# A first layer in 128x32 tiles instead of 128x64, in an attention kernel on eight cores

## The chip, the cores and the metric

The kernel runs on all 8 cores of one Trainium2 chip. Each core has TensorE (PE in the profile; its weight loads are PEld), VectorE (DVE), ScalarE (ACT), GpSimd (POOL) and SyncE (SP), 128 partitions of SBUF and PSUM, and 16 DMA engines. The cores share no data: each takes 256 of the 2,048 batch rows. The metric is the time on the device in microseconds (us) of the slowest core; lower is better.

## The reference

For each batch row there is a query of 128 numbers, and 200 keys of 128 numbers. A small network scores each key, a masked softmax makes weights of the 200 scores, and the output is the weighted sum of the keys:

```python
att_input = jnp.concatenate([q, keys, q - keys, q * keys], axis=-1)
h1 = jax.nn.relu(jnp.einsum('bsk,kh->bsh', att_input, W1) + b1)     # 512 -> 64
h2 = jax.nn.relu(jnp.einsum('bsh,hg->bsg', h1, W2) + b2)            # 64 -> 64
scores = (jnp.einsum('bsg,go->bso', h2, W3) + b3)[..., 0]           # 64 -> 1
scores = jnp.where(mask == 0, NEG_INF, scores)
weights = jax.nn.softmax(scores, axis=-1)
output = jnp.einsum('bs,bsd->bd', weights, keys)
```

All of it is in float32.

## The kernel before

The first layer is folded: for a fixed row the 512 inputs are linear in the key, so the kernel builds for each of its 256 rows a matrix `we` of 128x64 (VectorE L541, GpSimd L292) and multiplies it with the keys. The query's part goes into the bias `bias1`.

A core works in 16 chunks of 16 rows, and each chunk in two steps of 8 rows; there are 32 steps. The keys of a chunk are 1,600 KB, laid with the 128 key elements on the partitions, and lie in a ring of 7 buffers. SyncE issues them in order (L249); from the eighth chunk on it first waits until the chunk that held the buffer is summed.

In a step TensorE does this:

- layer 1 (L454), two groups of 4 rows: for each row a matmul with a 128x64 weight tile over 200 columns. Even rows go to PSUM partitions 0 to 63, odd ones to 64 to 127, so two tiles lie side by side in the array;
- in every odd step from the third on, layer 3 (L491) of a chunk: eight matmuls with 128x32 weight tiles, four side by side;
- a burst of "broadcasts" (L508): bf16 matmuls with 64x64 tiles that spread a row's softmax weights over all partitions;
- layer 2 of the step before (L466): 64x64 tiles over 400 columns;
- a second burst of broadcasts.

A float32 matmul of the program is two passes, each a weight load and a matmul in the trace; a bf16 one is one. So the 4 matmuls of a layer-1 group are 8 records, and the 8 of a step 16.

ScalarE applies bias and relu (L361, L371) and the exponentials (L380). VectorE takes the masked copy of the scores (L572), the maximum (L576), the reciprocal (L579), and for every row a multiply and sum of broadcast weights with the keys (L592), which gives the output. GpSimd splits the softmax weights into three bf16 parts (L302 to L313).

The order on each engine is the order in which the program is written; a plan made ahead (`PLAN`, `BANK`) says which broadcasts stand where and which PSUM bank they use. TensorE waits by semaphores for keys, weights, relus, free banks and the parts; each wait is an instruction of its own on its queue.

Of the kernel before, what the change touches and what calls it, by code (L numbers as in the profile page):

```python
# [18 lines left out]
B, S, D, H = 2048 // NCORES, 200, 128, 64  # L19
# [10 lines left out]
RING = 7  # L30
# [39 lines left out]
def l3_step(n):  # L70
    return 2 * n + 3
# [18 lines left out]
def units_at(t, place):  # L90
    return PLAN[2 * t + place] if 0 <= 2 * t + place < len(PLAN) else []
# [17 lines left out]
def summed_through(k):  # L109

    return 2 * (k + 1 - sum(x <= k for x in HELPED))
# [26 lines left out]
def build_program():  # L138
# [6 lines left out]
    with ExitStack() as ctx:  # L145
        def sb(name, shape, dt=F32):
            return ctx.enter_context(nc.sbuf_tensor(name, shape, dt))

        def ps(name):
            return ctx.enter_context(nc.psum_tensor(name, [P, 512], F32))  # L150
# [4 lines left out]
        ring = sb("ring", [P, RING, CB * S])  # L155
        we = sb("we", [P, B, H])
# [29 lines left out]
        ps_1 = [ps("ps_10"), ps("ps_11")]  # L186
# [42 lines left out]
        @block.sync  # L229
        def _(sp):  # L230

            def load_mask(part, n0, n1):
                for q in range(QUADS):
                    sp.dma_start(mask_sb[32 * q:32 * q + R4 * PARTS, n0:n1, :],
                                 mask[q * R4 * PARTS:(q + 1) * R4 * PARTS, n0:n1, :]).then_inc(mask_loaded[part], 16)

            sp.dma_start(par[:, 0:EARLY], params[:, 0:EARLY]).then_inc(early_loaded, 16)
            for i, (n, i0, i1) in enumerate(PIECES):
                sp.dma_start(ring[:, n, i0 * S:i1 * S], keys[n][:, i0 * S:i1 * S]).then_inc(first_keys[i], 16)
                if i == MASK_AFTER:  # L240
                    sp.wait_ge(mask_cleared, 1)
                    load_mask(0, 0, MASK_FIRST)
            for n in range(PIECES[-1][0] + 1, NCH):
                if n == RING - 1:
                    load_mask(1, MASK_FIRST, NCH)
                if n >= RING:

                    sp.wait_ge(rows_summed, CB * (n - RING + 1))
                sp.dma_start(ring[:, n % RING, :], keys[n]).then_inc(keys_loaded[n % RING], 16)  # L249
            for part in range(OUT_PARTS):  # L250
                rows = slice(part * B // OUT_PARTS, (part + 1) * B // OUT_PARTS)

                sp.wait_ge(rows_summed, summed_through(rows.stop // 2 - 1))
                if rows.stop == B:
                    sp.wait_ge(help_summed, 2 * len(HELPED))
                sp.dma_start(out[:, rows], out_t[:, rows]).then_inc(stored, 16)
            sp.wait_ge(stored, 16 * OUT_PARTS)
# [163 lines left out]
        @block.tensor  # L421
        def _(pe):
            pe.wait_ge(warm_ready, 1)
            for _ in range(WARM):
                pe.matmul(ps_b[0][:, :], warm[:, 0:P], warm[:, :], start=True, stop=True)
            pe.wait_ge(w1_ready, 2)
            for half in range(2):
                mm = pe.matmul(ps_2[0][half * H:(half + 1) * H, 0:B // 2], w_query[:, :], q_t[:, half:B:2],
                               start=True, stop=True)
            mm.then_inc(qw_done, 1)  # L430
            pe.wait_ge(params_loaded, 16)

            def layer1(t, j):
                k, n = 2 * t + j, t // 2
                i0 = 4 * k % CB
                if n <= PIECES[-1][0]:
                    for i, piece in enumerate(PIECES):
                        if piece[:2] == (n, i0):
                            pe.wait_ge(first_keys[i], 16)
                elif i0 == 0:  # L440

                    pe.wait_ge(keys_loaded[n % RING], 16 * (n // RING + (n % RING > PIECES[-1][0])))
                if 4 * k < WE_ROWS:
                    pe.wait_ge(we_rows, k + 1)
                elif 4 * k == WE_ROWS:
                    pe.wait_ge(we_slice, 1)
                if k >= 2:

                    pe.wait_ge(relu1_done, k - 1)
                for u in range(2):  # L450
                    for half in range(2):
                        r = 4 * k + 2 * u + half
                        i = r % CB
                        mm = pe.matmul(ps_1[k % 2][half * H:(half + 1) * H, u * S:(u + 1) * S], we[:, r, :],  # L454
                                       ring[:, n % RING, i * S:(i + 1) * S], start=True, stop=True)
                mm.then_inc(l1_done, 1)

            def layer2(t):

                pe.wait_ge(relu1_done, 2 * t + 2)  # L460
                for half in range(2):
                    if t >= 1:

                        pe.wait_ge(relu2_done, 2 * (t - 1) + half + 1)
                    for j in range(2):
                        mm = pe.matmul(ps_2[half][j * H:(j + 1) * H, 0:QT], w2[half * H:(half + 1) * H, :],  # L466
                                       h1[half * H:(half + 1) * H, t % 2, j, :], start=True, stop=True)
                    mm.then_inc(l2_done, 1)

            def free_bank(use, number):  # L470

                bank, former = BANK[use, number]
                if former and former[0] == "scores":
                    pe.wait_ge(masked, former[1] + 1)
                elif former and former[1] in HELPED:
                    pe.wait_ge(help_copied, HELPED.index(former[1]) + 1)
                elif former:
                    pe.wait_ge(rows_summed, summed_through(former[1]))
                elif bank == BANKS - 1:

                    pe.wait_ge(we_rows, WE_ROWS // 4)
                return ps_b[bank]

            def layer3(n):
                pe.wait_ge(relu2_done, 4 * (n + 1))
                if n == 0:
                    pe.wait_ge(w3_ready, 1)
                bank = free_bank("scores", n)
                for u in range(2):
                    for q in range(QUADS):  # L490
                        mm = pe.matmul(bank[32 * q:32 * (q + 1), 0:S], w3_sb[:, u, :],  # L491
                                       h2[:, n % 2, q // 2, q % 2, u * S:(u + 1) * S], start=u == 0, stop=u == 1)
                mm.then_inc(l3_done, 1)

            def broadcast(units):


                for k in units:
                    if k == 0:
                        pe.wait_ge(sel_ready, QUADS)  # L500
                    pe.wait_ge(parts_ready, UNITS[k][0] + 1)
                    free_bank("unit", k)
                for j in range(2):
                    for k in units:
                        n, u, q = UNITS[k]
                        pair = slice(64 * (q // 2), 64 * (q // 2 + 1))
                        for half in range(2):
                            mm = pe.matmul(ps_b[BANK["unit", k][0]][half * H:(half + 1) * H, j * SC:(j + 1) * SC],  # L508
                                           sel[pair, q % 2, 2 * u + j, :], parts[pair, n % 2, :],
                                           start=True, stop=True)  # L510
                        if j == 1:
                            mm.then_inc(bc_done, 1)

            for t in range(LAST_STEP):
                if t < NSTEP:
                    layer1(t, 0)
                    layer1(t, 1)
                for n in range(NCH):
                    if t == l3_step(n):
                        layer3(n)  # L520
                broadcast(units_at(t, 0))
                if 1 <= t <= NSTEP:
                    layer2(t - 1)
                broadcast(units_at(t, 1))
# [124 lines left out]
```

## Time and profile before

| | us |
|---|---|
| median of 3 runs | 147.84 |
| lowest and highest run | 144.44, 149.92 |
| profiled execution, its own time | 144.0 |
| its span on the slowest core (core 4) | 142.5 |
| spans of the 8 cores | 139.1 to 142.5 |
| VectorE busy | 126.5 |
| TensorE busy | 120.2 |
| ScalarE busy | 88.9 |
| GpSimd busy | 75.9 |

The span runs from the first to the last instruction on the slowest core; the execution's own time is 1.5 us longer. Busy times count an engine as busy while any of its instructions is. The profile also gives a chain of waits: it starts at the last instruction and goes back at each step to what released it, or to the instruction before it on the same engine. "issue" in it, and behind an idle time, means that the engine waited for nothing that the profile shows. The DMA queues are listed by kind; the queues of kind "instruction" bring the program's own code.

### The profile page before, as it was taken

What the parts mean: (1) busy time and instruction counts of PE and PEld (TensorE: products, weight loads), DVE (VectorE), ACT (ScalarE), POOL (GpSimd) and SP (SyncE); (2) the same over time, 40 slices, a digit from 0 to 9 for tenths busy, and PEclk for the clock granted to TensorE, in tenths of its full rate; (3) what the DMA queues carried; (4) which work ended last, traced back from release to release, by engine and by line L of the source; (5) the groups of instructions that cost most, each with busy time, mean ns of one, the idle gap of its engine ahead of it and who ended that gap; (6) DMA issues with size and microseconds to landing.
All of it is one profiled execution on the core that took longest, in us unless ns stands there. A gap on an engine that the chain in (4) does not pass through costs nothing.

```text
span 142.5 us, 5597 instructions; the slowest of 8 cores (139.1 to 142.5 us)
## 1 busy us (share of the span) xinstructions
PE 120.2 (84%) x1547; PEld 67.3 (47%) x1547; DVE 126.5 (89%) x672; ACT 88.9 (62%) x236; POOL 75.9 (53%) x160
## 2 busy tenths in 40 slices
PE   4779893939999999999999599899999999676150
PEld 1335462526555555555565365556656555232010
DVE  1599997997899999899999969999998999899994
ACT  0173853906868677676859577868594959551071
POOL 7599999898998933242425160424251506050560
PEclk9999999996999999999999999999999999985555
DMA  4999999999999998867667585667600000000000
GB/s 76 249 289 300 294 356 326 347 331 337 177 220 420 334 328 236 268 166 301 199 266 234 233 248 221 212 255 230 253 0 7 2 5 0 7 0 0 0 7 18
DMA packets 3821, 27.61 MB, mean 194 GB/s; under 512 B 624, under 2 KB 880, under 8 KB 2080
## 3 DMA queue, kind: packets, MB, share of 16 engines
q1 hardware_dynamic: 3648, 27.22, 59.7%
q8 instruction: 14, 0.23, 0.7%
q14 instruction: 15, 0.12, 0.3%
q10 hardware_dynamic: 144, 0.04, 0.1%
HBM read 27.13 MB, written 0.13 MB: 191 GB/s over the span
## 4 chain that ended last, share of the span: by engine, by line
PE 64%; DVE 22%; issue 7%; DMA 3%; DVEq 1%; ACT 1%; ACTq 0%
PE ps L454 28%; PE ps L466 17%; DVE we L541 15%; PE ps_b L508 11%; PE ps_b L491 7%; DVE junk L592 5%; DMA par<-params 3%; DVE w_sb L553 1%; DVE nmax L576 1%; ACT pr L380 1%; DVE sc L572 1%; PE ps L508 0%; DVEq L585 0%; DVE ps_b L534 0%; DVEq L591 0%
## 5 line engine op out<-in xcount | busy, mean ns | idle before, releaser
L592 DVE SCALAR_TENSOR_TENSOR junk<-ring,ps_b 128x200 f32<-128x200 f32 x242 | 88.0, 424 | 2.8 <-PE ps_b L508 2.4
L454 PE MATMUL ps<-ring,we 128*64 128x200 f32 x512 | 54.5, 356 | 1.6 <-DVE we L541 1.4
L361 ACT ACTIVATE h<-ps,bias 128x200 f32<-128x200 f32 x128 | 45.3, 432 | 5.6 <-PE ps L454 4.8
L454 PEld LDWEIGHTS ps<-ring,we 128*64 128x64 f32 x512 | 36.8, 144 | 15.3 <-issue 10.5
L466 PE MATMUL ps<-h,par 64*64 64x400 f32 x256 | 34.8, 522 | 4.0 <-ACT h L371 2.3
L371 ACT ACTIVATE h<-ps,par 128x400 f32<-128x400 f32 x64 | 34.6, 600 | 2.0 <-PE ps L466 2.0
L302 POOL TENSOR_SCALAR high<-pr,par 128x201 bf16<-128x201 f32 x16 | 7.1, 443 | 49.7 <-DVE pr L579 49.6
L508 PE MATMUL ps_b<-parts,sel 64*64 64x201 bf16 x492 | 25.6, 268 | 7.3 <-DVE junk L592 4.7
L292 POOL TENSOR_SCALAR we<-par,w_key 128x144 f32<-128x144 f32 x64 | 31.5, 599 | 0.0
L380 ACT ACTIVATE pr<-sc,nmax 128x200 f32<-128x200 f32 x16 | 7.4, 463 | 31.4 <-DVE nmax L576 31.4
L508 PEld LDWEIGHTS ps_b<-parts,sel 64*64 64x64 bf16 x492 | 12.5, 109 | 30.6 <-issue 30.3
L541 DVE SCALAR_TENSOR_TENSOR we<-par,ps_b 128x64 f32<-128x64 f32 x112 | 21.7, 274 | 0.0
L592 DVE DVE_READ_ACCUMULATOR junk<-ring,ps_b 128x1 f32 x242 | 20.1, 83 | 0.0
L466 PEld LDWEIGHTS ps<-h,par 64*64 64x64 f32 x256 | 10.2, 134 | 10.0 <-issue 8.9
L491 PE MATMUL ps_b<-h,w_sb 128*32 128x200 f32 x240 | 13.3, 339 | 0.0
L313 POOL TENSOR_TENSOR parts<-rest,middle 128x201 bf16<-128x201 f32 x16 | 9.1, 572 | 3.2 <-PE ps_b L508 2.5
L305 POOL TENSOR_TENSOR rest<-pr,high 128x201 f32<-128x201 f32 x16 | 9.2, 572 | 2.4
L572 DVE COPY_PREDICATED sc<-mask_sb,ps_b 128x200 f32<-128x200 int32 x15 | 5.7, 382 | 3.8 <-PE ps_b L491 3.8
L491 PEld LDWEIGHTS ps_b<-h,w_sb 128*32 128x32 f32 x240 | 6.3, 109 | 5.5 <-issue 4.4
L307 POOL TENSOR_SCALAR middle<-rest,par 128x201 bf16<-128x201 f32 x16 | 7.0, 440 | 2.8 <-POOL rest L305 2.8
L576 DVE TENSOR_REDUCE nmax<-sc 128x1 f32<-128x200 f32 x16 | 5.7, 357 | 0.1
L288 POOL COPY sc<-neg 128x200 f32<-128x200 f32 x16 | 5.6, 351 | 0.1
(33 smaller groups left out, 37.6 us busy)
## 6 DMA issues: line engine op xcount, KB each, us to landing
ring<-keys SPq DMA_DIRECT2D x13, 1600.0 KB, 9.5
ring<-keys SPq DMA_DIRECT2D x4, 800.0 KB, 13.4
ring<-keys SPq DMA_DIRECT2D x4, 400.0 KB, 6.9
mask_sb<-mask SPq DMA_DIRECT2D x4, 121.9 KB
par<-params SPq DMA_DIRECT2D x1, 256.0 KB, 4.0
out<-out_t SPq DMA_DIRECT2D x2, 64.0 KB, 4.6
mask_sb<-mask SPq DMA_DIRECT2D x4, 28.1 KB
par<-params ACTq DMA_DIRECT2D x1, 37.0 KB, 4.2
```

Of the source, the lines that this page charges most:

```text
L292: ins = nc.gpsimd.tensor_scalar(we[:, WE_ROWS:, h], q_t[:, WE_ROWS:], w4[:, h:h + 1], w_key[:, h:h + 1], ALU.mult, ALU.add)
L305: nc.gpsimd.tensor_tensor(rest[:, :], pr[:, b, :], high[:, :], ALU.add).then_inc(split, 1)
L313: nc.gpsimd.tensor_tensor(parts[:, b, :], rest[:, :], middle[:, :], ALU.add).then_inc(parts_ready, 1)
L361: ins = nc.scalar.activation(h1[:, t % 2, j, u * S:(u + 1) * S], ps_1[k % 2][:, u * S:(u + 1) * S], ACT.Relu, bias=bias1[:, 2 * k + u:2 * ...
L371: nc.scalar.activation(h2[:, n % 2, t % 2, half, :], ps_2[half][:, 0:QT], ACT.Relu, bias=par[:, B2_AT:B2_AT + 1]).then_inc(relu2_done, 1)
L380: nc.scalar.activation(pr[:, n % 2, 0:S], sc[:, n % 2, :], ACT.Exp, bias=nmax[:, n % 2:n % 2 + 1], accum_out=rsum[:, n % 2:n % 2 + 1]).the ...
L454: mm = pe.matmul(ps_1[k % 2][half * H:(half + 1) * H, u * S:(u + 1) * S], we[:, r, :], ring[:, n % RING, i * S:(i + 1) * S], start=True, s ...
L466: mm = pe.matmul(ps_2[half][j * H:(j + 1) * H, 0:QT], w2[half * H:(half + 1) * H, :], h1[half * H:(half + 1) * H, t % 2, j, :], start=True ...
L491: mm = pe.matmul(bank[32 * q:32 * (q + 1), 0:S], w3_sb[:, u, :], h2[:, n % 2, q // 2, q % 2, u * S:(u + 1) * S], start=u == 0, stop=u == 1)
L508: mm = pe.matmul(ps_b[BANK["unit", k][0]][half * H:(half + 1) * H, j * SC:(j + 1) * SC], sel[pair, q % 2, 2 * u + j, :], parts[pair, n % 2 ...
L541: ins = nc.vector.scalar_tensor_tensor(out=we[:, r, :], in0=w4, scalar=q_t[:, r:r + 1], in1=w_key_ps, op0=ALU.mult, op1=ALU.add)
L592: nc.vector.scalar_tensor_tensor(out=junk[:, m % JUNK, :], in0=ring[:, n % RING, i * S:(i + 1) * S], scalar=bank[:, j * SC + S:(j + 1) * S ...
```

## The change

Each layer-1 matmul with a 128x64 weight tile becomes two with 128x32 tiles over the same keys: columns 0 to 31 of `we` go to the first 32 PSUM partitions of the row's half, columns 32 to 63 to the next 32. What is computed, and where it lands, stays the same. The last of the 8 matmuls of a group now signals `l1_done`. Two lines are added, so that all lines behind L452 have a number that is higher by two in the changed kernel.

```diff
@@ -451,8 +451,10 @@
                     for half in range(2):
                         r = 4 * k + 2 * u + half
                         i = r % CB
-                        mm = pe.matmul(ps_1[k % 2][half * H:(half + 1) * H, u * S:(u + 1) * S], we[:, r, :],
-                                       ring[:, n % RING, i * S:(i + 1) * S], start=True, stop=True)
+
+                        for c in range(half * H, (half + 1) * H, 32):
+                            mm = pe.matmul(ps_1[k % 2][c:c + 32, u * S:(u + 1) * S], we[:, r, c % H:c % H + 32],
+                                           ring[:, n % RING, i * S:(i + 1) * S], start=True, stop=True)
                 mm.then_inc(l1_done, 1)
```

No instruction changes its place. On TensorE's queue an odd step in the middle of the kernel stood as follows before (each row is the source line, the operation, output and inputs, and the output's size; xN says how often it repeats):

```order
L454 MATMUL ps_10<-ring,we 64x200 x4
L454 MATMUL ps_11<-ring,we 64x200 x4
L491 MATMUL ps_b2<-h2,w3_sb 32x200 x8
L508 MATMUL ps_b3<-parts,sel 64x201 x2
L508 MATMUL ps_b0<-parts,sel 64x201 x2
```

The same place in the changed kernel:

```order
L456 MATMUL ps_10<-ring,we 32x200 x8
L456 MATMUL ps_11<-ring,we 32x200 x8
L493 MATMUL ps_b2<-h2,w3_sb 32x200 x8
L510 MATMUL ps_b3<-parts,sel 64x201 x2
L510 MATMUL ps_b0<-parts,sel 64x201 x2
```

Layer 1 has twice the matmuls, with the output size that layer 3 has behind it; all else stands as it did. TensorE's program grows from 3,588 to 4,612 instructions (loads, matmuls and waits).

## Rows read from the trace of the kernel before

**Rows 1.** Page: busy us and share of engines; 40 slices, tenths.
```profile
PE 120.2 (84%) x1547; PEld 67.3 (47%) x1547; DVE 126.5 (89%) x672; ACT 88.9 (62%) x236; POOL 75.9 (53%) x160
...
PEclk9999999996999999999999999999999999985555
DMA  4999999999999998867667585667600000000000
```

**Rows 2.** Chain of waits, core 4: start us, us, what; one chunk.
```profile
57.27 1.50 PE ps L454 x16
58.77 0.81 PE ps_b L491 x16
59.59 0.30 PE ps_b L508 x8
59.88 0.67 PE ps L466 x8
60.56 0.17 PE ps_b L508 x8
60.73 1.50 PE ps L454 x16
62.23 0.30 PE ps_b L508 x8
62.53 1.29 PE ps L466 x8
63.83 0.27 PE ps_b L508 x8
```

**Rows 3.** Stretches, core 4: length, busy PE, PEld, DVE, ACT, POOL, clock, DMA share, GB/s.
```profile
72.42:79.25 6.83, 6.83 (x101) 4.04 (x104) 6.46 (x38) 5.20 (x15) 2.32 (x5) 1.00 0.70 253
79.25:87.22 7.97, 6.45 (x100) 4.02 (x104) 6.61 (x38) 5.50 (x15) 2.31 (x5) 1.00 0.72 260
```

**Rows 4.** Timeline of PE, core 4: start us, us, engine, line, operation, [idle before].
```profile
79.99 0.37 PE L508 MATMUL ps_b<-parts,sel 64*64 64x201 bf16 x8
81.88 1.01 PE L466 MATMUL ps<-h,par 64*64 64x400 f32 x8 [1.52 <-issue]
```

**Rows 5.** Timeline of PE, core 0.
```profile
37.76 0.90 PE L454 MATMUL ps<-ring,we 128*64 128x200 f32 x8
40.33 0.90 PE L454 MATMUL ps<-ring,we 128*64 128x200 f32 x8 [1.68 <-issue]
```

**Rows 6.** Timeline of PE, core 3.
```profile
88.78 0.28 PE L508 MATMUL ps_b<-parts,sel 64*64 64x201 bf16 x2 [1.43 <-issue]
```

**Rows 7.** Page: DMA queue, kind: packets, MB, share of 16 engines.
```profile
q8 instruction: 14, 0.23, 0.7%
```

**Rows 8.** DMA queues, core 4: 69.4 to 79.2 us, then 79.2 to 79.5.
```profile
q1 hardware_dynamic: 224, 2.66, 77.8%
...
q8 instruction: 1, 0.02, 18.9%
```

**Rows 9.** DMA queues, core 0: 40.4 to 45.5 us, then 45.5 to 45.8.
```profile
q1 hardware_dynamic: 134, 1.42, 89.2%
...
q8 instruction: 1, 0.02, 22.1%
```

**Rows 10.** DMA queues, core 4: 108.3 to 108.6 us.
```profile
q8 instruction: 1, 0.02, 25.4%
```

**Rows 11.** Groups of DVE, core 4, 58.9 to 59.3 us: busy us, mean ns.
```profile
L592 DVE SCALAR_TENSOR_TENSOR junk<-ring,ps_b 128x200 f32<-128x200 f32 x2 | 0.8, 424 | 0.0
```

**Rows 12.** Cores: span and mean granted clock.
```profile
core 6: 139.1 us, clock 0.950
```

**Rows 13.** Timeline of PE, core 4, behind the weights' last wait.
```profile
30.84 0.37 PE L508 MATMUL ps_b<-parts,sel 64*64 64x201 bf16 x8 [2.21 <-DVE we L541]
```

**Rows 14.** Chain of waits, core 4, the layer-1 group behind it.
```profile
33.02 2.39 PE ps L454 x16
```

## The prediction

> **What bounds the kernel now.** I read the page's busy shares and the slices of the span first, then the chain of waits, then single stretches, then TensorE's idle gaps. VectorE is busy for 89% of the span, TensorE for 84% [rows 1]: neither share decides. The chain does. From about 31 to 121 us it is one run of TensorE pieces without a gap; one chunk of 16 rows (two steps) stands in [rows 2]. Its nine pieces add to 6.81 us, and VectorE is busy for only 6.46 us of such a chunk [rows 3]. So TensorE paces 90 us, some 13.2 chunks, and VectorE has 0.36 us per chunk to spare. Before 31 us VectorE builds weights; after 121 us it has 20 us of sums left; the change touches neither.
>
> A second thing is seen in the same stretch. One chunk takes 7.97 us instead of 6.83 [rows 3], with TensorE idle for 1.52 us before a layer-2 matmul, released by "issue": it waited for nothing that the profile shows [rows 4]. Cores 0 and 3 have the same kind of gap, 1.68 and 1.43 us, in the middle of a group [rows 5, 6]. I counted TensorE's instructions up to each: a load and a matmul for every record and one per wait, 3,588 in all (1,547 + 1,547 [rows 1] + 494 waits). The gaps stand before numbers 697 (core 0), 1,977 (core 4) and 2,233 (core 3). 1,977 is 697 + 5 x 256, 2,233 another 256. And the queue q8 brought 14 packets of instructions, 0.23 MB [rows 7]: 16.4 KB a packet and 64 bytes for each of 3,588, thus 256 instructions a packet. These gaps are **TensorE waiting for its own code**.
>
> How long does a block take to come? On core 4, number 1,721 (256 ahead of the gap) is one chunk of 221 instructions and 35 more, 8.0 us, ahead of the gap's start at 80.36: about 72.2. The packet started only at 79.2 to 79.5; up to there the DMA engines carried keys at 77.8% [rows 8]. The gap ended at 81.88, 2.6 us after the packet started. On core 0, number 697 ran at 40.33 [rows 5] and the next packet started at 45.5 to 45.8, behind keys at 89.2% [rows 9]: 5.2 us, and with the same 2.6 us a round trip of 7.8. Once the keys are through, a packet starts at 108.3 to 108.6 [rows 10], after number 2,745 at about 105.0 (counted in the same way): 3.3 + 2.6 = 5.9 us. A block is asked for when the one before it is entered, and it queues behind key transfers. Today a block lasts 256/221 x 6.82 = 7.9 us, just over 7.8: the fetch is hidden with almost nothing in hand.
>
> The Trainium skill (Runtime: NRT & Kernel Launch, section Instruction fetch mechanics) says of the 256-instruction refill that crossing a block boundary is mostly hidden, since the sequencer dispatches slower than the blocks arrive. By that rule the code costs nothing and the sum would be the first rival's. The gaps of 1.43 to 1.68 us at multiples of 256 speak against it here.
>
> **The change, part by part.** *Streaming.* Each of the 4 matmuls of a layer-1 group becomes 2, of half the columns. Layer 3 has that shape already: 16 matmuls in 0.81 us. A change of shape costs 0.13 us: layer 4's broadcast (L508) takes 0.17 us behind layer 2, which has its shape, and 0.30 us behind another [rows 2]. Without it layer 3 needs 0.68/16 = 42 ns a matmul, four side by side; layer 1 needs 1.37/16 = 86 ns, two side by side. Twice as many at 42 ns is 1.36 us: no gain and no loss. Bounds: 42 ns is an upper bound from a short group; if the loads or the doubled reads of the keys held a group of four up by a fifth, that is 0.27 us on each of 26 layer-1 groups, +7 us; nothing in the trace of layer 3, whose four streams run at once, shows it, so I take 0.
>
> The Trainium skill (TensorE: Matmul & The Clock Gate, section Step-by-step: what each phase is for) gives about 62 ns per matmul for decoding in firmware when the hardware decoder is off. The 32 matmuls of a new layer-1 group would then need 1.98 us, and this sum +16 us. Layer 3's 42 ns show that this limit is not in force here.
>
> *Shape changes.* In odd steps layer 3 follows layer 1 directly: one change fewer per chunk, -0.13 us; the smaller first load may give up to 0.03 more, so I take -0.15. Even steps keep theirs. 13.2 x 0.15 = **-2.0 us** (bounds -1.7 and -2.1). VectorE's 0.36 us of slack lets all of it through.
>
> *Semaphores, other engines.* No wait is added; the last matmul of a group still signals. ScalarE, GpSimd, the key queue: the same instructions. VectorE's sums took 424 ns beside layer 3 [rows 11], their mean over the kernel, so four streams cost it nothing.
>
> *Code.* 64 more instructions in each chunk: 285 for 221; 4,612 for 3,588 in all, 18 packets for 14. A chunk would take 6.82 - 0.15 = 6.67 us, a block 256/285 x 6.67 = 6.0 us. This is below the 7.8 us of a fetch that meets keys, and just above the 5.9 us of one that does not. From 31 to 58 us the DMA slices stand at 8 or 9 tenths [rows 1], so every fetch meets keys: 27/7.8 = 3.5 blocks at 7.8 - 6.0 = 1.8 us each, **+6.3 us**, less 0.4 us by which the sequencer is ahead of the array. From 58 to 104 us the keys come in one transfer per chunk, with about 2 us free behind each, and a slower TensorE asks for keys later, which widens the gap; I leave the stalls there as in the profiled run (1.9 us, already in its span). After 104 us: 5.9 against 6.0, nothing. In the first 31 us TensorE waits for weights and covers its fetches.
>
> **Sum.** 144.0 (the profiled execution; its span is 142.5) - 2.0 + 6.3 - 0.4 = 147.9 us. The lowest run shown, 144.44, stands 0.4 above the profiled one, the median of three, 147.84, 3.8 above it: the three scatter by 5.5 us. I put the prediction on the level of the lowest, **148.3 us**; a median of few runs may lie up to 3.4 higher.
>
> **Rivals.**
> 1. *The fetch stays hidden*: the round trip shrinks with the block, because part of it is not time but instructions (the packet may be asked for only when the old block has left the array). For it: the quiet packet on core 4 started 3.3 us after the boundary, though the DMA engines were free; core 6 shows no such gap and is done in 139.1 us [rows 12]. Then only the shape changes count: 144.4 - 2.0 = 142.4; 140.5 if the 1.9 us of gaps go too. It decides once a fetch beside keys takes less than 6.0 us. Chance 0.27.
> 2. *The forecast*, +1.5 to +6 us around 148.3. Chance 0.47.
> 3. *Fetches keep meeting keys* through 104 us. 46 us hold 7.2 blocks; 1.8 us each is +13, for half of them +6.5: 154.8. Gaps above 2 us may also bring the lower of the two clocks (1.2 for 2.4 GHz): after the idle 2.21 us that ends at 30.84 [rows 13] the slice of the granted clock falls to 6 tenths [rows 1], and a layer-1 group took 2.39 instead of 1.50 us [rows 14]. Against it: free DMA time grows as TensorE slows. Chance 0.17.
> 4. *Four streams are slower in layer 1 than in layer 3*, since pairs of them read the same keys: +7 - 2.0, 149.4, beside any code stalls. Chance 0.09.
>
> The change of shape itself cannot fail to be there: all L454 matmuls become 32 columns wide.
>
> **Range and chances.** 142 to 154.5 us: from the first rival to the half-caught third; its tail and the 140.5 are left out. About 2% is what a measurement of this kernel can tell from no change, 2.9 us on 144.4. Slower by more: most of 2 (0.33), 3 (0.17), part of 4 (0.05), 0.55. Faster by more needs 2.9 us where the shape changes give 2.0, thus the end of code gaps: 0.07. Within: 0.38.
>
> **What the profile will show.** If right: 18 packets in q8; L454's group as long as before (1.50 us, 32 matmuls) and layer 3's down from 0.81 to 0.68; "issue" gaps of TensorE between 31 and 60 us of 1 to 2 us each, every 256 instructions, now in most blocks and on every core; VectorE's idle time up, its busy time the same. Wrong: no gaps between 31 and 60 us (rival 1), a layer-1 group above 1.6 us (rival 4), gaps through 104 us and a lower granted clock (rival 3).

## The result, and the profile after

The changed kernel takes 157.16 us (median of 4 runs, 155.99 to 157.99); the kernel before, run beside it, takes 146.98 us (4 runs, 144.44 to 149.92). The kernel before has a slower state, and two of its four runs fell in it; without them (144.44 and 146.12 us stay) the ratio is 1.081, with a 95% interval of 1.065 to 1.098. The change makes the kernel slower by 8%, and the time lies outside the range of 142 to 154.5. The profiled execution took 157.46 us, its span 155.9 us on core 0; the other cores lie between 146.9 and 152.3 us.

The page of the changed kernel, with the lines that answer to [rows 1] and [rows 7] (busy us, share of the span, instructions; the slices in tenths; the queue's packets, MB and share):

```profile
PE 119.5 (77%) x2059; PEld 64.4 (41%) x2059; DVE 126.5 (81%) x672; ACT 89.0 (57%) x236; POOL 75.5 (48%) x160
...
PEclk9968999999955999999999968999999999999655
DMA  3999999999995283847292808339830000000000
...
q8 instruction: 18, 0.29, 0.7%
```

No engine has more to do than before: TensorE 119.5 us against 120.2, VectorE 126.5 in both. The span grew by 13.4 us, and all of it is idle time. The packets are the 18 that were forecast. The granted clock falls to 5 tenths of full speed in two slices, 42.9 to 50.7 us, and to 6 tenths at about 90 us, where before it stood at 9.

Layer 1 and layer 3 themselves do what was forecast. From the chain of waits of core 0 (start us, us, what), a stretch without a gap:

```profile
99.67 1.49 PE ps L456 x32
101.16 0.68 PE ps_b L493 x16
101.84 0.30 PE ps_b L510 x8
```

Layer 1's group takes 1.49 us with 32 matmuls, where it took 1.50 with 16, and layer 3 behind it 0.68 instead of 0.81 [rows 2]. A chunk there, in the table of stretches with the columns of [rows 3]:

```profile
98.08:104.77 6.69, 6.69 (x131) 3.75 (x132) 6.47 (x38) 5.19 (x15) 2.32 (x6) 1.00 0.25 78
```

6.69 us for 6.83: -0.14, where -0.15 was forecast. The time is lost between such chunks. TensorE's waits on core 0 (what waited, for what: us, times, longest), and the costliest group of the page:

```profile
PE ps L456 <- issue: 11.1, 5, 6.9
```

```profile
L594 DVE SCALAR_TENSOR_TENSOR junk<-ring,ps_b 128x200 f32<-128x200 f32 x242 | 88.2, 423 | 11.1 <-PE ps_b L510 11.0
```

Layer 1's instructions stood for 11.1 us for "issue", 6.9 of them at once, and VectorE's sums then waited 11.0 us for broadcasts that came late. The chain of the same core gives the places:

```profile
37.92 0.53 PE ps L456 x8
38.45 6.88 issue
45.33 2.23 PE ps L456 x24
47.56 0.48 PE ps_b L510 x8
...
65.46 0.33 PE ps_b L493 x6
65.79 1.88 issue
67.67 0.86 PE ps_b L493 x10
...
74.19 0.65 issue
...
81.36 1.55 issue
...
89.22 1.94 issue
91.16 0.38 PE ps_b L510 x4
91.54 2.83 PE ps L456 x32
...
110.46 1.31 issue
```

Three things are to be seen. The large gaps lie 7 to 8.5 us apart, or several times that; counted in instructions (loads, matmuls and waits) every one of them, on all 8 cores, begins behind number 947 or a multiple of 256 further on, within one. So they are the code gaps of the prediction. They run up to 114 us, not up to 60. And the first is of another size: 6.88 us here, 4.7 to 6.9 on the eight cores.

After a gap the clock is low. The 24 matmuls behind the first take 2.23 us, where 24/32 of 1.49 are 1.12; the group at 91.54 takes 2.83.

When the code came, the DMA view of core 0 tells: in the first stretch, 33 to 42.7 us, there is no instruction packet of TensorE, in the next 0.3 us there is one (queue, kind: packets, MB, share of the 16 engines):

```profile
q1 hardware_dynamic: 234, 2.06, 99.2%
...
q8 instruction: 1, 0.02, 22.9%
```

This is the block that begins at 947. If it is asked for when 691 is entered, as the prediction has it, that was between 31.7 and 32.7 us. The packet started after 42.7 and TensorE went on at 45.33, about 2.6 us later. The round trip was thus about 13 us where the prediction had 7.8: the packet stood in line for 10 to 11 us, not 5.2. Core 0 is the longest; on the other seven cores the packet started 7.4 to 8.8 us after 691 was entered, and the round trip was 10 to 11.5 us.

In front of every later gap of more than 0.3 us the same count gives, on all cores, 3.4 to 6.0 us in line and 2.2 to 2.9 us from the packet's start to the first instruction: about 6 to 8.6 us in all, where a block lasts 6.0.

The Trainium skill (Runtime: NRT & Kernel Launch, section Instruction fetch mechanics) says that the cost of crossing a 256-instruction boundary is mostly hidden. These traces go against it: 4.7 to 6.9 us at one boundary, on every core, and up to 2.1 us at single later ones.

**The balance**, core 0 after against core 4 before. The last matmul of layer 1 starts at 135.3 and at 121.2 us, +14.1. The same group of layer 1 stands in both chains early on, first on core 4 before, then on core 0 after:

```profile
36.55 1.50 PE ps L454 x16
```

```profile
34.60 1.49 PE ps L456 x32
```

So core 0 was 2.0 us ahead before the first gap: core 4 had got its weights 0.7 us later and then run a group at the low clock (2.39 us, [rows 14]). The change has no part in that. From there on: gaps by "issue" 14.67 against 1.92 us, +12.75; the low clock after them about +3.2, an estimate summed over the slowed groups; the shape, -0.14 us in each of 12 chunks, -1.7. With the -2.0 that makes 12.3 of 14.1. The 1.8 us left lie in part beside the gaps: a group that a gap cuts takes longer in its two pieces than whole, as layer 3 at 65.46 us with 0.33 + 0.86 us for 0.68. The rest is not assigned.

### The profile page after: what moved, and what is told of

It reads as the page before. It is cut to its first block, busy times and chain, and to the rows that moved or that the text cites. A ratio compares the mean times of both kernels' runs of the same rounds, so it can differ in the third digit from the quotient of the medians.

```text
span 155.9 us, 6621 instructions; the slowest of 8 cores (146.9 to 155.9 us)
## 1 busy us (share of the span) xinstructions
PE 119.5 (77%) x2059; PEld 64.4 (41%) x2059; DVE 126.5 (81%) x672; ACT 89.0 (57%) x236; POOL 75.5 (48%) x160
## 4 chain that ended last, share of the span: by engine, by line
PE 59%; DVE 21%; issue 15%; DMA 2%; ACT 1%; DVEq 1%; ACTq 0%
PE ps L456 26%; PE ps L468 16%; DVE we L543 14%; PE ps_b L510 10%; PE ps_b L493 6%; DVE junk L594 5%; DMA par<-params 2%; DVE w_sb L555 1%; PE ps L510 1%; ACT h L371 1%; DVE nmax L578 1%; PE ps L493 1%; DVE sc L574 0%; ACT pr L380 0%; DVEq L587 0%
## 5 line engine op out<-in xcount | busy, mean ns | idle before, releaser
L594 DVE SCALAR_TENSOR_TENSOR junk<-ring,ps_b 128x200 f32<-128x200 f32 x242 | 88.2, 423 | 11.1 <-PE ps_b L510 11.0
L456 PE MATMUL ps<-ring,we 128*32 128x200 f32 x1024 | 56.1, 354 | 15.0 <-issue 11.1
L361 ACT ACTIVATE h<-ps,bias 128x200 f32<-128x200 f32 x128 | 45.3, 430 | 19.5 <-PE ps L456 19.0
L456 PEld LDWEIGHTS ps<-ring,we 128*32 128x32 f32 x1024 | 32.3, 114 | 33.4 <-issue 25.9
L510 PE MATMUL ps_b<-parts,sel 64*64 64x201 bf16 x492 | 25.0, 266 | 9.9 <-DVE junk L594 4.5
L510 PEld LDWEIGHTS ps_b<-parts,sel 64*64 64x64 bf16 x492 | 11.9, 108 | 34.3 <-issue 34.1
L380 ACT ACTIVATE pr<-sc,nmax 128x200 f32<-128x200 f32 x16 | 7.4, 463 | 31.7 <-DVE nmax L578 31.7
L493 PE MATMUL ps_b<-h,w_sb 128*32 128x200 f32 x240 | 13.9, 336 | 1.9 <-issue 1.9
L493 PEld LDWEIGHTS ps_b<-h,w_sb 128*32 128x32 f32 x240 | 8.5, 111 | 4.7 <-issue 2.7
```

Of the source, the lines that this page charges most:

```text
L361: ins = nc.scalar.activation(h1[:, t % 2, j, u * S:(u + 1) * S], ps_1[k % 2][:, u * S:(u + 1) * S], ACT.Relu, bias=bias1[:, 2 * k + u:2 * ...
L380: nc.scalar.activation(pr[:, n % 2, 0:S], sc[:, n % 2, :], ACT.Exp, bias=nmax[:, n % 2:n % 2 + 1], accum_out=rsum[:, n % 2:n % 2 + 1]).the ...
L456: mm = pe.matmul(ps_1[k % 2][c:c + 32, u * S:(u + 1) * S], we[:, r, c % H:c % H + 32], ring[:, n % RING, i * S:(i + 1) * S], start=True, s ...
L594: nc.vector.scalar_tensor_tensor(out=junk[:, m % JUNK, :], in0=ring[:, n % RING, i * S:(i + 1) * S], scalar=bank[:, j * SC + S:(j + 1) * S ...
```

## The experiments

Two questions come out of this. Is it the number of instructions at all, or the four streams? And what makes the fetch so slow: the key transfers ahead of it, as predicted, or something else at 38 us?

### Instructions without the tile shape

```diff
-                    for half in range(2):
+                    for c in range(2):
+                        for half in range(2):
...
+                            i, c0 = r % CB, c * S // 2
+                            mm = pe.matmul(ps_1[k % 2][half * H:(half + 1) * H, u * S + c0:u * S + c0 + S // 2], we[:, r, :],
+                                           ring[:, n % RING, i * S + c0:i * S + c0 + S // 2], start=True, stop=True)
```

The kernel before, 128x64 tiles kept, with each layer-1 matmul split in two over 100 columns each.

> Layer 1 keeps its 128x64 tiles, but each matmul is split into two over 100 columns each: as many TensorE instructions as the change has (4,612), and the tile shape of before. Theory A (TensorE waits for its code: 256 instructions a block, fetched behind key transfers): as slow as the changed kernel or 2 us slower, 155 to 160 us, with one idle time of 4 to 7 us by issue at 38 to 46 us and several of 0.5 to 2 us behind it, at instruction numbers 256 apart. Theory B (the 128x32 tiles themselves are slow in layer 1: four streams, pairs of which read the same keys): like the kernel before, 144 to 149 us.

Measured: 159.0 us (158.37 to 159.4), ratio 1.083 [1.068, 1.098]; the kernel before, in 13 runs beside it, 147.55 (142.81 to 149.0). Against the three lowest of these (142.81 to 144.69) the ratio would be 1.11. The timeline of TensorE on core 4 (start us, us, engine, line, operation, idle before):

```profile
39.69 0.56 PE L455 MATMUL ps<-ring,we 128*64 128x100 f32 x8
45.74 0.60 PE L455 MATMUL ps<-ring,we 128*64 128x100 f32 x4 [5.49 <-issue]
```

The gap stands at the same place with 5.49 us (3.3 to 5.8 on the eight cores), and gaps of 0.2 to 2.4 us each follow. Layer 1's group takes 1.52 us with twice the matmuls. The tile shape has no part in the loss; twice the instructions in layer 1 bring all of it, and without the shape's 2 us of gain the kernel ends 2 us later.

### Key transfers taken out

```diff
+                part = CB * S if n < RING else S
+                sp.dma_start(ring[:, n % RING, 0:part], keys[n][:, 0:part]).then_inc(keys_loaded[n % RING], 16)
```

From chunk 7 on only the first of a chunk's 16 key rows is brought (100 KB for 1,600). The kernel leaves the others out and computes the same matmuls over what the ring held, so its output is not that of the reference and its work the same. Done to the changed kernel and to the kernel before.

> The changed kernel, but the key transfers of chunks 7 to 15 carry only the first of 16 rows (100 KB of 1,600); the other rows are left out and keep what the ring held. Theory A: the idle time at 38 to 46 us stays (the transfers of chunks 5 and 6 are whole), those behind 55 us go, 3 to 8 us on the slowest core: 149 to 152 us. Theory B: 157 us as before, since the matmuls are the same.

> The kernel before with the same thinned key transfers of chunks 7 to 15 (the other rows are left out). Theory A: its idle times by issue at 80 to 90 us go, 0 to 1.9 us by core: 142 to 145 us. Theory B says nothing of it; if key traffic slowed something else, more than 3 us would go here as well.

Measured: changed kernel 147.15 us (146.69 to 148.12), ratio 1.029 [1.023, 1.035]; kernel before 142.01 (141.5 to 145.03), 0.965 [0.950, 0.979], beside the 13 runs of the last experiment. The page and the chain of core 6 of the changed one:

```profile
DMA  3999999999985000101010101101000000000000
...
38.88 0.52 PE ps L457 x8
39.40 6.33 issue
45.73 2.23 PE ps L457 x24
```

With the transfers gone after 50 us no gap there is over 0.18 us, and the changed kernel is 10 us faster than with them. The kernel before loses its gaps after 50 us too. What that is worth is uncertain: 5.5 us between the medians of all runs, but 1.7 between the lowest three of either (141.5 to 142.28 against 142.81 to 144.69), which is nearer to the 0 to 1.9 us of gaps that went. But the gap at 39 us stays, 3.9 to 6.3 us, on every core: it belongs to what was issued before. The changed kernel came out under the 149 to 152 that I had expected: the later gaps and their low clock cost more than I had counted, 14.67 less 6.88, or 7.8 us, of gaps on core 0 alone. The 5.1 us left between the two thinned kernels are about the first gap (3.9 to 6.3), with its low clock (about 1.1: 24 matmuls in 2.23 us for 1.12), less the shape's gain.

### Only the odd steps changed

```diff
+                        width = 32 if t % 2 and t >= 3 else H
+                        for c in range(half * H, (half + 1) * H, width):
+                            mm = pe.matmul(ps_1[k % 2][c:c + width, u * S:(u + 1) * S], we[:, r, c % H:c % H + width],
```

128x32 tiles only where layer 3 follows layer 1; this keeps the gain of the shape with half of the added instructions.

> 128x32 tiles in layer 1 only in the odd steps from the third on, where layer 3 follows; 128x64 in all others. All 16 changes of shape are saved, with 480 more instructions in place of 1,024. Theory A: a block of 256 instructions lasts 6.7 us instead of 6.0, so less waits on code: 146 to 152 us, and the idle time at about 40 us depends on where the block boundary falls. Theory B: half of the loss, about 151 us, spread evenly over the odd steps with longer layer-1 groups.

Measured: 152.36 us (151.23 to 152.72), ratio 1.035 [1.021, 1.049]; against the three lowest runs of the kernel before it would be 1.06. The chain of core 2:

```profile
70.06 0.33 PE ps_b L494 x7
70.39 1.61 issue
72.00 0.69 PE ps_b L494 x9
...
78.69 0.34 PE ps_b L494 x8
79.03 1.06 issue
80.08 0.55 PE ps_b L494 x8
...
86.62 0.66 PE ps_b L494 x10
87.28 0.53 issue
```

A chunk now has 253 instructions, so a block ends in nearly every chunk at the same place, inside layer 3, three instructions later each time. Over all cores more than half of these ends come with a gap, 0.2 to 2.9 us. A block lasts 6.8 us here, 7.9 before and 6.0 in the changed kernel, and the time falls between the two as well.

### Key transfers paced

```diff
+KEY_PIECES, PACED, IN_FLIGHT = 4, 5, 3
...
+                    if n >= PACED and len(issued) >= IN_FLIGHT:
+                        m, q = issued[-IN_FLIGHT]
+                        sp.wait_ge(keys_loaded[m % RING][q], 16 * (m // RING + (m % RING > PIECES[-1][0])))
+                    part = slice(p * CB * S // KEY_PIECES, (p + 1) * CB * S // KEY_PIECES)
+                    sp.dma_start(ring[:, n % RING, part], keys[n][:, part]).then_inc(keys_loaded[n % RING][p], 16)
```

All keys come, but each chunk in 4 transfers of 400 KB, from chunk 5 on at most 3 of them in flight; from chunk 7 on each also waits for 4 more summed rows. On the changed kernel, on the kernel before, and on the kernel with only the odd steps changed.

> The changed kernel with its keys brought in four transfers of 400 KB per chunk. From chunk 5 on at most three are in flight, and those of chunks 7 to 15 also wait for 4 more summed rows each, so they no longer come as one block of 1,600 KB. TensorE waits for each quarter (36 more waits). Theory A, with a packet of code waiting behind all key data queued ahead of it: a fetch waits 1 to 4 us for at most 1,200 KB; the idle time at 38 us shrinks from 5 to 7 us to 0 to 1 and those behind it to under 0.5: 142 to 147 us. If instead the wait is a fixed delay in busy DMA engines, nothing changes: 155 to 159 us.

> The kernel before with the same quartered and paced key transfers. Theory A: its own idle times by issue (0 to 3.4 us by core) go: 141 to 144 us.

> The same paced key transfers, with 128x32 tiles only in the odd steps. Theory A: no waits on code and all saved changes of shape, 1.5 to 2 us below the paced kernel before: 139.5 to 143 us.

Measured, with the kernel before at 147.25 us (7 runs, 142.41 to 149.81) beside them: changed 147.08 (146.48 to 148.01), before 144.47 (142.73 to 145.71), odd steps 143.49 (141.75 to 144.29). Page of the paced changed kernel, and its waits on core 6; then the chain of core 1 with the odd steps:

```profile
DMA  3999999969997997986978988797850000000000
...
PE ps L464 <- issue: 3.5, 4, 1.3
```

```profile
58.72 1.53 PE ps L465 x32
60.25 0.68 PE ps_b L502 x16
```

The DMA engines still carry the same bytes, now spread over nearly the whole stretch (5 to 9 tenths up to 113 us) instead of in bursts, and the code gaps of layer 1 shrink from 11.1 us to 3.5. Over all lines the gaps by "issue" from 31 us on fall from 8.0 to 14.7 us to 2.6 to 6.6, by core; with the idle times at a boundary that end for VectorE, 4.5 to 6.6 are left, of which 2.7 to 4.9 lie before 50 us. So what a packet waits for is what is queued ahead of it, not the load of the DMA engines as such. The changed kernel gains 10 us by this alone. For the kernel before no gain is shown: 2.8 us lie between the medians, but its lowest run is 142.73 us with paced keys and 142.41 without. The version with the odd steps has 0 to 1.2 us of gaps on each core; its 143.49 us missed the 139.5 to 143 expected and are 1.0 below the paced kernel before, less than the scatter of either.

### One whole transfer at a time

The same edit with `KEY_PIECES, PACED, IN_FLIGHT = 1, 5, 1`, on the changed kernel: transfers of 1,600 KB, but never two in the queue.

> The changed kernel; whole transfers of 1,600 KB, but from chunk 5 on each is issued only when the one before it has landed. Theory A with the queue ahead as the delay: a packet waits for one transfer at most (about 5 us) instead of two, so the idle time at 38 us falls from 5 to 7 us to 1 to 3; those behind 55 us stay, since there only one transfer was under way before as well: 152 to 156 us.

Measured: 157.46 us (155.12 to 159.52), a miss. The first gap did shrink, to 0.6 to 4.9 us. But a transfer that is alone takes mostly 6.5 to 9 us, so one or the other was in flight most of the time, and in front of the gaps packets of code waited 3.4 to 7.5 us. From the chain of core 0:

```profile
58.02 1.82 issue
...
65.94 2.16 issue
```

Two transfers in the queue are not needed; behind one of 1,600 KB the wait and the 2.2 us or more from the packet's start come to more than a block lasts (6.0 us). With 3 of 400 KB at most 1,200 KB stand ahead.

### The mask's transfer out of the way

Between the keys of chunks 5 and 6 the kernel issues the rest of the mask: packets of 10,400 bytes, 48 of them on each core, in the changed kernel between 33 and 41 us and 0.9 to 1.1 us each in the mean of a core. The view of the DMA packets of core 0 from 36 to 43 us, in the changed kernel:

```profile
DMA packets 145, 1.14 MB, mean 163 GB/s; under 512 B 49, under 2 KB 49, under 8 KB 49
```

The DMA engines are occupied (99.2% above) but move 163 GB/s. The key packets of 12,800 bytes are as slow there, 1.04 us in the mean on core 0 where they take 0.58 after 60 us. That is just where the packet asked for at 32 us stands in line. The kernel before shows how much depends on the moment: by the same count its block 691 was asked for at 30.8 to 32.3 us, 1.8 us earlier in the mean of the cores than block 947 in the changed kernel, and its packet waited 4.7 to 5.8 us. On core 0 of the kernel before it came between 36.3 and 36.6 us:

```profile
q8 instruction: 1, 0.02, 48.9%
```

```diff
-MASK_AFTER, MASK_FIRST = 5, 3
+MASK_AFTER, MASK_FIRST, MASK_REST = 5, 8, 9
...
-                if n == RING - 1:
+                if n == MASK_REST:
```

More of the mask comes with its first part (8 of 16 chunks for 3), the rest behind the keys of chunk 8, in packets of 6,400 bytes.

> The changed kernel with another split of the mask: the first transfer brings 8 of 16 chunks (it was 3), and the rest is issued behind chunk 8's keys, at about 50 us, instead of between the keys of chunks 5 and 6. In the trace of before and after the mask's rest runs from 35 to 43 us in 48 packets of 10,400 bytes that take 0.95 us each, twice as long as the larger key packets, and in this stretch the DMA moves half as much; the packet of code asked for at 32 us starts only at 40 to 43. Theory A1 (the large idle time at 38 us comes from the mask's transfer in front of the packet): it falls from 5 to 7 us to 1 to 3, and the time by 3 to 4 us to 153 to 154. Theory A2 (it comes from the two queued key transfers alone): it stays above 4 us, 156 to 158 us.

> The kernel before with the mask split alone. Theory A1: its idle times at 38 to 47 us (0 to 2 us by core) go, those at 80 to 90 us stay: 143.5 to 147 us, no difference that can be measured, or 1 us faster.

Measured: changed kernel 153.58 us (150.69 to 154.71), kernel before 145.5 (143.92 to 147.95), ratio 0.9995 [0.994, 1.005]; the untouched kernel before is at 145.43 beside them. The same view, and the chain of core 6, of the changed kernel with the mask moved:

```profile
DMA packets 196, 2.15 MB, mean 307 GB/s; under 512 B 28, under 2 KB 28, under 8 KB 28
...
38.89 0.52 PE ps L456 x8
39.41 1.67 issue
41.08 1.22 PE ps L456 x24
```

The gap at 39 us is 0.7 to 2.5 us on the eight cores, no longer 4.7 to 6.9, and in front of it the packet waited 4.1 to 5.7 us for 7.4 to 10.2. The matmuls behind it run at full clock (24 in 1.22 us, for 2.23). So the two queued key transfers alone do not make the large gap. Place and packet size of the mask were changed together here; which of them counts is open. Between the medians, 157.16 and 153.58, lie 3.6 us; the four runs with the mask moved spread over 4 us, and the trace is that of the lowest, 150.69. The gap is 2.7 to 4.8 us shorter by core, but others take its place: core 6 now has one of 3.08 us at 53.22, in a later block. In the kernel before, whose boundaries fall at other moments, the mask's place makes no difference to the time.

### Both remedies

> The changed kernel with quartered, paced keys and the mask split. Theory A1: the idle times at 38 and 45 us, 3 to 5 us together with paced keys alone, fall under 2 us: 144 to 146 us against 147.1. Theory A2: 147 us.

> 128x32 tiles in the odd steps alone, quartered and paced key transfers, and the mask split as in the run above: meant to beat both kernels. Theory A1: no idle time on code above 0.3 us on any core, 141 to 143.5 us against 144 to 147.5 of the kernel before. Theory A2: as with the paced keys alone, 143.5 us.

The paced kernels with the mask moved as well. Measured: changed kernel 146.38 us (145.45 to 146.82), ratio 1.011 [1.0015, 1.020]; odd steps 142.94 (140.49 to 146.98), ratio 0.978 [0.967, 0.989]. With both, the changed kernel's first gap is at most 1.3 us and its gaps by "issue" from 31 us on add to 1.3 to 5.4 by core. So 10.8 of its 157.16 us are back, and it still does not beat the kernel before: 0.4 us beyond the 144 to 146 expected. The version with half the added instructions has one gap from 31 us on, 0.71 us on core 6 (none above 0.3 was expected), and does beat the kernel before, by 2.2% (1.1 to 3.3). It has the lowest median of all kernels run on their full input (the thinned one at 142.01 leaves keys out). Its lead over the paced kernel before (144.47, another session) is within the scatter, and the kernel before with both remedies was not run. So it is not shown that the tile shape is what wins; its own gain, 0.13 us a chunk, gives 2 us at most.

## Why the prediction was wrong, by its own steps

**TensorE paces 31 to 121 us, VectorE has slack.** Right: VectorE's busy time is the same, and its waits are for broadcasts.

**The idle gaps are TensorE waiting for its own code, a block of 256 instructions.** Right, and shown: every gap stands at a multiple of 256 from the first, doubling the instructions without the shape gives the same loss, and pacing the transfers takes most of it away. The prediction's numbers 697, 1,977 and 2,233 are 5 or 6 too high: in the program's order the gaps begin behind 691, 1,972 and 2,228, which are multiples of 256 apart within one.

**Streaming 0, shape change -2.0 us.** Right: 1.49 us for layer 1's group, 0.68 for layer 3, -0.14 us a chunk, which is -1.7 over the 12 chunks of the balance. Rival 4 is out.

**Code from 31 to 58 us, +6.3 - 0.4 us.** This term failed by its size. It took the round trip of 7.8 us, from one packet of the kernel before, for that of every packet that meets keys; the prediction's own figures for core 4, 72.2 and 79.2 us, already made it 7.0 + 2.6 = 9.6. The -0.4 beside it has no row behind it. With blocks of 6.0 us the packet for instruction 947 was asked for at 32 to 34 us, with the mask's rest and two transfers of keys queued or under way, and took 10 to 13 us. The one gap was 4.7 to 6.9 us where 1 to 2 were forecast; with the mask elsewhere it was 0.7 to 2.5. I had not looked at what stood in the queue at the new time of the request, only at how busy the DMA engines were.

**58 to 104 us, stalls as before.** This step failed too. The argument was that a slower TensorE asks for keys later and leaves the DMA engines free in between. They were free in between (slices from 0 to 9 tenths after 50 us), but a packet whose request falls into a transfer waits for much of that transfer, and with a block of 6.0 us that shows at most boundaries. After 50 us each core had 2.1 to 6.6 us more of gaps than the same core before, and taking the transfers out brought them to 0.18 us at most. Nor was there nothing after 104 us: the keys came until 107 to 116 us by core, and six cores have a gap of 1.0 to 1.4 us between 103 and 115 us.

**The low clock** stood in rival 3 only, tied to gaps above 2 us. In the 4 us from 45.3 on it stood at 0.50 to 0.53 on cores 0, 1, 5 and 7, at 0.72 to 0.74 on cores 3 and 4 and at 0.91 to 0.92 on cores 2 and 6, where the gap had ended at 43 us. It cost about 3.2 us on core 0 in all, some of it behind gaps under 2 us (1.94 us at 89.22).

**The rivals.** Rival 3 (154.8 us, chance 0.17) was nearest: gaps through 104 us, as its mark said, and the low clock. It too lacked the first gap's size; its 7.2 blocks (46 us hold 7.7 of 6.0 us) of 1.8 us were too large each, the later gaps being 0.2 to 2.1 us, 4 to 6 of them on a core. That its time comes nearest is thus partly luck: one gap too small and several too large. Rival 1, the fetch stays hidden, is refuted by the gaps on all 8 cores. The rival that was missing is the one that decides about the largest gap: a block boundary that moves to a moment when the queue is slow to drain.

**The level.** The prediction added its terms to an execution of 144.0 us, the level of the lowest run of the kernel before, and the profiled one after, 157.46, is at the level of the median. Part of the 13.5 us between them can be scatter of the kernel before, whose runs lie between 144.4 and 149.9. The miss of 8.9 us against 148.3 is not: the four runs of the changed kernel lie within 2 us. Of it the gaps explain 6.9 us (12.75 where 5.9 were forecast) and the low clock 3.2, where nothing was; these are figures of one pair of cores, and that they add to about the miss is no proof of either.

**Still open.** How the DMA engines choose between a packet of code and the key packets, and why all packets are slow while the mask's of 10,400 bytes are under way, was not tried. Nor is the spread of the 8 cores' first gap, 4.7 to 6.9 us, explained. That a block is asked for when the one before it is entered is read from the times of the packets; no row shows the request itself.

The Trainium skill (DMA: Bandwidth & Descriptors, section Queues, rings and completion order) says that each DMA engine goes round between the queue rows that have work, and drains some 9 to 17 descriptors of one row before it turns to the next. A key transfer of 1,600 KB is 128 rows of 12,800 bytes, 8 for each of the 16 engines; so by that rule, as an estimate, a code packet may stand behind the whole of one, and not behind one row. The runs agree with it: with whole transfers one at a time the packets in front of the gaps waited 3.4 to 7.5 us, with pieces of 400 KB layer 1's gaps fell from 11.1 to 3.5 us. No run here shows a single turn.

## What to carry to other kernels

Count instructions, not only cycles: a change that keeps every engine's busy time but adds instructions to the pacing engine shortens the time that a block of 256 lasts, and as soon as that falls below the time that its fetch takes in the queue, the engine stands still. Here a block went from 7.9 to 6.0 us, and the fetch beside keys took 6 to 9. Read the fetch time at the new moment of the request, from what is queued there, and not as a mean; the packets of the instruction queue and the number of the instruction behind each "issue" gap show it. Where such gaps are found, small transfers with few in flight helped as much here (147.08 us) as leaving most of the bytes out (147.15), and a stretch of slow packets does not belong where the engine crosses a boundary.

## What the runs showed of the hardware

- In front of the changed kernel's gaps over 0.3 us, TensorE's code packet started 3.4 to 6.0 us after the block before was entered, and 7.4 to 10.2 us where the mask's transfer stood in its way; 2.2 to 2.9 us pass from its start to the first instruction of the block. With hardly a key transfer left (block 3,763, entered at 114 to 123 us) it started after 1.6 to 2.2 us, and no gap followed.
- While the mask's packets of 10,400 bytes are under way (0.9 to 1.1 us each, key packets beside them 1.04 on core 0) core 0 moves 163 GB/s; with the mask elsewhere the same 7 us carry 307 GB/s.
- A transfer of 1,600 KB that is alone in its queue takes mostly 6.5 to 9 us (medians 7.6 and 7.8 us on cores 0 and 4, 50 to 115 us).
- After 6.88 us of idleness TensorE was granted half its full clock (1.2 of 2.4 GHz) for two slices, and 24 matmuls took 2.23 us; after 1.67 us at the same place they took 1.22.
- 128x32 tiles, four side by side, stream 200 float32 columns at 42 to 47 ns a matmul in both layers (0.68/16 and 1.49/32), without loss where pairs read the same keys.
